# Self-attention, cross-attention and expert block on eight cores: the first head weights split in two transfers, and the last two context tiles moved

### What is the reference?

```python
x = _layernorm(x + _L0_attn_ref(x, wq, wk, wv, wo), axis=-1)     # 8 heads of 128, rope, causal
x = _layernorm(x + _L0_xattn_ref(x, ctx_1024, cos, sin, ...), axis=-1)
x = _layernorm(x + _L0_ffn_ref(x, ...), axis=-1)                 # attention, 16 heads of 8, then 2 of 8 experts

# cross-attention: 16 heads of 64
q = (lat @ Wq)                      # lat, ctx: LayerNorm of latents and of context
k, v = jnp.split(ctx @ Wkv, 2, axis=-1)
k = apply_rope(k, cos[None, None], sin[None, None])
attn = jnp.clip(jnp.einsum('bhnd,bhsd->bhns', q, k) * scale, -11.0, 11.0)
attn = jax.nn.softmax(attn, axis=-1)
out = jnp.einsum('bhns,bhsd->bhnd', attn, v)
return out.transpose(0, 2, 1, 3).reshape(b, n, INNER) @ Wo + bo
```

### Which lines change?

The weights of heads 0 and 1 come in two transfers of 128 KB instead of one of 256 KB, with the transfer of the rope tables between them; `head_rows(0)` waits for the first and `head_rows(1)` for the second. The opening idle products become 7 instead of 5. Key tile (3,1), number 14, moves from before the transposes of the normalised rows to behind them. Value tile (1,3), number 15, moves from behind the transposes into step 0 of the cross-attention, behind the queries of the second group of heads, with its copy behind that group's query copy; its bank changes from 5 to 0, for which it waits until the first queries are copied out.

```diff
--- before.py
+++ after.py
@@ -186,7 +186,7 @@
 
     in_const, in_xT, in_rope, in_ctx, in_vec, in_xtok, in_cs = sems(
         "in_const in_xT in_rope in_ctx in_vec in_xtok in_cs")
-    in_aw = [sem(f"in_aw{c}") for c in range(4)]
+    in_aw = [sem(f"in_aw{c}") for c in range(5)]
     in_xw = [sem(f"in_xw{c}") for c in range(4)]
     in_wvo = [sem(f"in_wvo{g}") for g in range(2)]
     in_late, in_ex, out_done = sems("in_late in_ex out_done")
@@ -276,12 +276,12 @@
     KV = [("key", 0, 0), ("key", 0, 1), ("key", 1, 0), ("key", 1, 1), ("value", 0, 0), ("value", 0, 1),
           ("value", 0, 2), ("key", 2, 0), ("value", 0, 3), ("key", 2, 1), ("value", 1, 0), ("value", 1, 1),
           ("key", 3, 0), ("value", 1, 2), ("key", 3, 1), ("value", 1, 3)]
-    KV_BANK = [2] * 7 + [7, 0, 1, 2, 0, 7, 0, 2, 5]
+    KV_BANK = [2] * 7 + [7, 0, 1, 2, 0, 7, 0, 2, 0]
 
 
     KV_MID = {3: 0, 8: 6, 9: 8}
     KV_END = {3: 1, 4: 2, 5: 3, 6: 4, 7: 5, 8: 7, 9: 9}
-    KV_NORM, KV_LATE = range(10, 15), range(15, 16)
+    KV_NORM, KV_LATE, KV_RING = range(10, 14), range(14, 15), range(15, 16)
 
 
     KV_DVE = [j for j, (kind, n, _) in enumerate(KV) if kind == "key" and n >= 2]
@@ -319,7 +319,7 @@
             slice(XV + 512 * n, XV + 512 * n + 512)
 
 
-    IDLE_START, IDLE_ROPE, IDLE_LN2, IDLE_T, IDLE_S, IDLE_LN3 = 5, 6, 10, 3, 6, 8
+    IDLE_START, IDLE_ROPE, IDLE_LN2, IDLE_T, IDLE_S, IDLE_LN3 = 7, 6, 10, 3, 6, 8
 
 
     COPY_ACT = (0, 1)
@@ -337,8 +337,12 @@
         def _(sp):
             sp.dma_start(xT[:], a["xT"]).then_inc(in_xT, 16)
 
+            def aw_first(u):
+                cs = slice(u * 256, u * 256 + 256)
+                sp.dma_start(aw[:, cs], a["a_w"][0][:, cs]).then_inc(in_aw[u], 16)
+
             def aw_part(c):
-                sp.dma_start(aw[:, c * 512:(c + 1) * 512], a["a_w"][c]).then_inc(in_aw[c], 16)
+                sp.dma_start(aw[:, c * 512:(c + 1) * 512], a["a_w"][c]).then_inc(in_aw[c + 1], 16)
 
             def xw_part(c):
                 cs = slice(c * 512, c * 512 + 512)
@@ -347,8 +351,9 @@
             def wvo_part(g):
                 sp.dma_start(awvo[:, g], a["a_wvo"][g]).then_inc(in_wvo[g], 16)
 
-            aw_part(0)
+            aw_first(0)
             sp.dma_start(a_rope, a["a_rope"]).then_inc(in_rope, 16)
+            aw_first(1)
             sp.dma_start(const[:], a["const"]).then_inc(in_const, 16)
             sp.dma_start(ctx_tok[:], a["ctx_tok"]).then_inc(in_ctx, 16)
             aw_part(1)
@@ -403,8 +408,8 @@
                     pe.wait_ge(a_vsb, 4)
                 elif KV_BANK[j] in (QK, QK + 1):
                     pe.wait_ge(a_rot, AH - 1 + KV_BANK[j] - QK)
-                elif KV_BANK[j] == PT:
-                    pe.wait_ge(a_pT, AH)
+                if j in KV_RING:
+                    pe.wait_ge(x_qT, 2)
                 if KV[j][0] == "key":
                     mm3(pe, bank(KV_BANK[j]), xw_hi[:, ws], xw_lo[:, ws], cT_hi[:], cT_lo[:]).then_inc(x_kv, 1)
                 else:
@@ -445,7 +450,7 @@
             def head_rows(u):
 
                 pe.wait_ge(in_xT, 16)
-                pe.wait_ge(in_aw[u // 2], 16)
+                pe.wait_ge(in_aw[u if u < 2 else u // 2 + 1], 16)
                 wait(pe, a_rot, u - 1)
                 for j in range(2):
                     ws = slice(u * 256 + j * P, u * 256 + j * P + P)
@@ -531,7 +536,6 @@
                 pe.wait_ge(x_ksum, rotated(n))
                 if s == 0:
                     pe.wait_ge(l_res, 1)
-                    drained(KV_LATE[0])
                 wait(pe, x_exp, 2 * s)
                 for c in range(2):
                     ks = slice((2 * j + c) * P, (2 * j + c + 1) * P)
@@ -604,6 +608,8 @@
                     scores(s)
                 if s == 0:
                     queries(1)
+                    for j in KV_RING:
+                        kv_tile(j)
                 if s in (3, 5):
                     denominators((s - 3) // 2)
                 if s == XS:
@@ -846,6 +852,8 @@
                                    ACT.Exp, scale=XD ** -0.5).then_inc(x_exp, 1)
                 if s == 0:
                     queries_copy(1, slice(0, 2))
+                    for j in KV_RING:
+                        kv_out(j)
                 if s in (2, 4):
                     queries_copy(s // 2 + 1, slice(0, 2))
 
```

### What did one profiled run look like?

How to read it: one execution, slowest core, us unless ns; L and a number is a source line. 1 busy time by engine, 2 the same in 40 slices (tenths; PEclk the granted TensorE clock), 3 DMA queues, 4 the chain that set the end, 5 groups by cost and what they waited for, 6 DMA issues and landing times.

```text
span 144.0 us, 3097 instructions; the slowest of 8 cores (140.7 to 144.0 us)
## 1 busy us (share of the span) xinstructions
PE 129.9 (90%) x1175; PEld 94.6 (66%) x1175; DVE 91.4 (64%) x209; ACT 72.8 (51%) x182; POOL 73.7 (51%) x72
## 2 busy tenths in 40 slices
PE   6694999999999998899999999898999798899980
PEld 1533866998888766666557756473746466599980
DVE  1097199999968691368669767466399984143132
ACT  4027337865775365535551550400779884274650
POOL 2037332699999799869879689924000000120001
PEclk9999699999999999999999999999999999999999
DMA  4999999100000189960000000000000000000000
GB/s 112 153 287 292 347 301 322 68 7 2 0 0 0 15 250 305 330 278 1 5 2 5 0 5 0 0 5 0 0 2 0 5 0 2 5 0 0 0 0 18
DMA packets 4926, 11.24 MB, mean 78 GB/s; under 512 B 808, under 2 KB 1584, under 8 KB 4912
## 3 DMA queue, kind: packets, MB, share of 16 engines
q1 hardware_dynamic: 4768, 11.04, 25.2%
q10 hardware_dynamic: 144, 0.01, 0.1%
HBM read 10.98 MB, written 0.07 MB: 77 GB/s over the span
## 4 chain that ended last, share of the span: by engine, by line
PE 51%; DVE 16%; issue 13%; POOL 7%; DMA 7%; SPq 2%; ACT 2%; POOLq 0%; DVEq 0%; ACTq 0%
PE PS L542 7%; DMA arena_a<-in_a_wvo 7%; PE PS L584 6%; PE PS L486 4%; PE PS L597 3%; PE PS L452 3%; POOL kT L1158 3%; POOL kT L1156 3%; DVE xrd L1002 2%; PE PS L657 2%; PE PS L91 2%; DVE arena_x L998 2%; PE PS L92 2%; PE PS L93 2%; PE PS L419 2%
## 5 line engine op out<-in xcount | busy, mean ns | idle before, releaser
L844 ACT ACTIVATE arena_x<-PS 128x1024 f32<-128x1024 f32 x16 | 15.5, 1022 | 17.2 <-PE PS L542 17.2
L998 DVE TENSOR_SCALAR arena_x<-arena_x 128x1024 f32<-128x1024 f32 x16 | 15.6, 997 | 10.7 <-ACT arena_x L844 10.7
L1171 POOL TENSOR_TENSOR arena_a<-arena_a 128x512 f32<-128x512 f32 x8 | 10.2, 1279 | 16.8 <-DVE arena_a L954 16.8
L542 PE MATMUL PS<-qS,kT 32*128 32x256 f32 x256 | 16.1, 387 | 1.4 <-POOL kT L1158 1.0
L584 PE MATMUL PS<-arena_x,xv 128*32 128x256 f32 x256 | 15.4, 381 | 0.4 <-DVE arena_x L998 0.4
L542 PEld LDWEIGHTS PS<-qS,kT 32*128 32x128 f32 x256 | 12.6, 184 | 4.8 <-issue 2.6
L98 PE MATMUL PS<-idle 128*128 128x512 bf16 x41 | 12.0, 438 | 1.3 <-POOL idle L1161 1.3
L584 PEld LDWEIGHTS PS<-arena_x,xv 128*32 128x32 f32 x256 | 8.0, 110 | 6.6 <-DVE arena_x L998 1.5
L452 PE MATMUL PS<-xT,arena_a 128*128 128x256 f32 x32 | 10.7, 475 | 1.3 <-DMA arena_a<-in_a_w 1.2
L1206 POOL TENSOR_TENSOR xs<-arena_x 128x512 f32<-128x512 f32 x8 | 11.3, 1442 | 0.6 <-DVE arena_x L998 0.6
L905 ACT ACTIVATE k_t<-PS,arena_a 128x128 f32<-128x128 f32 x32 | 9.1, 366 | 5.0 <-PE PS L715 5.0
(11 more groups left out here) (181 smaller groups left out, 296.6 us busy)
## 6 DMA issues: line engine op xcount, KB each, us to landing
arena_a<-in_experts SPq DMA_DIRECT2D x8, 514.0 KB, 9.2
arena_a<-in_a_w SPq DMA_DIRECT2D x4, 256.0 KB, 8.0
arena_x<-in_x_w SPq DMA_DIRECT2D x4, 256.0 KB, 9.8
arena_a<-in_a_wvo SPq DMA_DIRECT2D x2, 512.0 KB, 9.9
xwq<-in_x_w SPq DMA_DIRECT2D x1, 512.0 KB
x_wo<-in_x_wo SPq DMA_DIRECT2D x1, 512.0 KB
f_wqk<-in_f_wqk SPq DMA_DIRECT2D x1, 512.0 KB
arena_a<-in_a_rope SPq DMA_DIRECT2D x1, 256.0 KB, 5.7
```

Source lines behind the costliest of these rows:

```text
L542: last = pe.matmul(PS[:, SB + i, c * S:(c + 1) * S], kT[r, n, part, ks], qS[r, n % 2, part * S:(part + 1) * S], start=(part == 0), stop=(p ...
L844: act.activation(xp[:, s % 2, 2 * m:2 * m + 2, :, :].rearrange("p i c n -> p (i c n)"), PS[:, SB + 2 * m:SB + 2 * m + 2, :].rearrange("p a ...
L998: dve.tensor_scalar(p, p, CLIP_LO, CLIP_HI, ALU.max, ALU.min).then_inc(x_clip, 1)
L1171: pool.tensor_tensor(rot[:, k % 2, 0, :], rot[:, k % 2, 0, :], rot[:, k % 2, 1, :], ALU.add)\
```

### How fast was the old version?

| | |
|---|---|
| time before, median of 3 runs | 144.24 us (144.03 to 144.45) |
| profiled execution, its own time | 145.74 us |
| its span, slowest core (core 4) | 144.0 us |
| spans of cores 0 to 7 | 140.9, 141.7, 140.7, 141.7, 144.0, 141.3, 142.5, 142.9 us |
| mean granted TensorE clock, cores 0 to 7 | 0.999, 0.998, 1.000, 1.000, 0.986, 0.995, 1.000, 0.982 |
| granted clock from 14 to 20 us | 0.74 on core 4, 0.72 on core 7, 1.00 on the other six |
| busy on core 4: PE, DVE, POOL, ACT | 129.9, 91.4, 73.7, 72.8 us |
| TensorE busy from 20 to 48 us, core 4 | 27.76 of 28.00 us |
| TensorE busy from 48 to 58 us, core 4 | 8.80 of 10.00 us |

### What was expected?

The start was taken as bound by transfers, the border to the cross-attention as where time is gained: -0.54 for the moves + 0.1 for the split = -0.44, with a little for the clock -0.7, giving 143.5 us, range 142.0 to 144.5.

### Did it help?

Run time went up by 0.53%.

| | before | after |
|---|---|---|
| time, median of 22 runs each | 144.25 us | 145.45 us |
| ratio, 95% interval | | 1.0053 (1.0027 to 1.0079) |
| profiled execution, its own time | 145.74 us | 145.54 us |
| its slowest core's span | 144.0 us | 143.8 us |

What follows compares the result with a forecast made beforehand.

Steps and rivals of the forecast that it cites:

- The start is bound by the transfer of the value and output weights, and an earlier head 0 gains nothing: Start: first value-output product waits for 512 KB until 13.82 us; head 0's rotation about 0.4 us sooner is swallowed.
- The added transfer brings the weights 0.1 us later: Start: the extra descriptor set may push the 512 KB landing by 0 to 0.2 us; counted as +0.1.
- The moved tiles gain 0.54 us: Border to cross-attention: lT's activation 0.33 us sooner, query copy and first scores 0.54 us sooner, reaching the end.
- The further 0.2 us: Border to cross-attention: without value tile (1,3)'s copy ahead, the query copy gains 0.54 us, against 0.33 for lT.
- The moved value tile fits into the idle time of step 0: Cross-attention step 0: the tile's about 0.7 us of TensorE and its copy fit into 1.03 us idle before second scores.
- A little for the clock: Slowest core's start: clock, 0.74 after idling before 13.82 us, may stay up; takes the sum from -0.44 to -0.7.
- The slower case, 145.2 us: Start: split packets or later second head push the 512 KB past 14.8 us, more cores lose clock; about +1, chance 0.17.

### Why was the prediction wrong?

The forecast was 143.5 us and faster; measured were 145.45 us, a ratio of 1.0053 (1.0027 to 1.0079).

**The main cause of the loss is the two idle products added at the opening: they make more cores lose TensorE's clock behind the wait for the first value and output weights.** With the two tile moves and seven opening products but the old transfers the kernel took 1.0054 (1.0017 to 1.0090) of the time before; with the moves and five opening products 0.9972 (0.9936 to 1.0009). Per execution 3.4 of the eight cores had a mean granted clock at or under 0.99 with seven products, 0.55 with five; with the whole change 3.9, before 0.55 to 0.67. The slowest core had such a clock in 17 of 18 executions of the changed kernel, and in 14 of 29 of the kernel before. The time of the launch is that of the slowest core, so a loss that used to strike one core in about every second execution now strikes some core nearly every time.

**How firm this is.** The kernels with seven and with five products ran on different chips, each beside the kernel before, and on the first one's chip the loss shows in the ratio and the count but not in the medians over all executions (145.16 us, 145.29 before). A comparison within one chip agrees: with the split transfers and seven products but without the moves the kernel took 145.54 us, with the split, the moves and five products 144.28 us, and of these 1.26 us the moves are worth 0.4. The split is not the main cause: in the changed kernel with five products 1.3 cores had such a clock, and it took 1.0014 (0.9973 to 1.0055) of the time before. Whether the split has a small part is open: with five products the kernel took 144.28 us with it and 143.49 without, on one chip, but with seven products the ratios were 1.0040 and 1.0054.

**How it comes about.** With seven opening products TensorE works up to 4.49 us instead of 3.63 and idles less before the rows of head 0 (0.70 us against 1.60 on the average of the cores of the changed kernel and of the kernel before). So it reaches 2.4 GHz sooner: the six idle products behind the rows of head 1 took 1.46 to 1.56 us on six of eight cores of the changed kernel, against 2.2 to 2.7 us on five of eight before. The eight profiled executions of these two kernels and of the experiments say the same: where the six started before 9 us, they took 1.6 us or less on 23 of 28 cores with seven opening products, and on 2 of 16 with five. These six were what filled the time until head 0 was rotated. Run faster, they leave up to 1.5 us of idle time before the scores, and then the wait for the weights follows. On core 0 of the changed kernel the two idle times were 1.14 and 2.24 us; the granted clock from 13 to 19 us was 0.73, the value-output product took 2.08 us instead of 1.16, and 36.29 us instead of 34.77 passed until the self-attention was normalised. The fall costs 0.7 to 1.8 us per core. The link through the idle time was tested by filling it: with five more idle products before that wait the changed kernel took 0.9978 (0.9941 to 1.0015), with 0.7 cores per execution at or under 0.99.

The page "TensorE: Matmul & The Clock Gate" of the Trainium skill, section "HAM oscillation — how this bites in real kernels", describes kernels in which waits for transfers let the clock fall to half, so that the work behind them starts slowly. This case's trace agrees: behind the wait of 2.24 us on core 0 the granted clock was 0.73, and the product took 2.08 us instead of 1.16.

**Which cores fall is known only in part.** In the profiled executions of the kernel before, the changed kernel (twice), the moves alone, split and seven products without the moves, seven products without the split, five opening products, and the filled wait there are 64 cores. Of the 47 that idled 1.49 us or less before the weights none lost time behind them. Of the 17 that idled 1.53 us or more thirteen did. Those thirteen had idled 0.31 to 1.55 us before the scores too, twelve of them 0.87 us or more; the four that were spared 0.70 us or less, one of them with 3.00 us before the weights. Whether other things decide as well was not tried. The Trainium skill says on the same page, under "What's actually happening", that the monitor behind the gate runs freely and does not start anew with the kernel, so that the moment of a change of clock varies from run to run. What is seen here, a different set of cores in every execution of one program, is in line with it and does not prove it.

Step by step:

- *The start is bound by the transfer of the value and output weights, and an earlier head 0 gains nothing.* Right: the product that needs them starts at 13.12 us on the average of the cores before and at 13.16 after, while the rotation of head 0 started at 7.10 us instead of 7.38 on the average (0.4 us sooner was forecast).
- *The added transfer brings the weights 0.1 us later.* Neither shown nor excluded, and no run gives a price for it: the product that needs the weights starts at 12.63 us with the split and seven products and at 12.64 with the moves alone, but the cores of one execution lie over 1 us apart.
- *The moved tiles gain 0.54 us.* The direction was right and the size too high: they gained 0.4 us, 93.8 us before and 93.3 to 93.4 after from the first normalised row to the end, on every core. The activation of lT came forward by 0.43 us (0.33 forecast), and everything behind it by the same. The further 0.2 us was to come from the copy of value tile (1,3), which I took to hold up the query copy. It did not: the query copy starts 0.73 us behind the query product in the changed kernel, and 0.74 us in the kernel before (52.67 and 53.41 us). The copy had run in time that the query product needed anyway.
- *The moved value tile fits into the idle time of step 0.* Right: the idle time before the second scores went from 1.03 to 0.34 us. They still start 0.10 us behind the exponentials.
- *A little for the clock, which "may stay up with later idle products": -0.26 us.* This is the step that failed, in sign: by the ratios with seven and five products (1.0054 against 0.9972, both with the moves and the old transfers) the two added products cost about 1.2 us, and by the two times within one chip about 0.9 us. I counted the added products as filling, and did not ask what a sooner clock does to the six products behind them, whose duration is the filling of the next gap.
- *The slower case, 145.2 us, if the weights land past 14.8 us and more cores lose the clock.* Its time nearly came true, and the clock too, but not its condition: the weights did not come later (13.16 us on the average against 13.12); TensorE came to the wait earlier (the scores of head 0 started at 10.85 us against 11.15) and had idled before.

### What carries over to other kernels?

Filler products are measured in number but work by their time: when the clock rises sooner the same number fills little more than half the time (1.46 us against 2.62 for six), so after a change at the start look at the idle time ahead of each wait on every core, not at the count. When the time is that of the slowest of eight cores, count the cores that lose the clock over many executions, as one profile shows only one draw. Time a change to the filling apart from the change that it comes with: here the 0.4 us gained by moving two tiles was hidden by two products put in beside them.

### What was not expected of the hardware?

A clock that falls early can cost nothing. Core 1 of the changed kernel, by windows:

```profile
9.00:13.00 4.00, 2.99 (x11) 1.44 (x9) 3.84 (x15) 1.61 (x4) 2.80 (x4) 0.77 1.00 279
13.00:19.00 6.00, 5.60 (x33) 4.59 (x33) 3.90 (x9) 3.28 (x9) 3.34 (x3) 1.00 1.00 325
```

It was granted a reduced clock before 13 us and has a mean of 0.985, the lowest of all eight. But from 13 us, when its weights were there, the clock was full again, and its span is 141.3 us. So a count of cores by their mean clock counts some that lost no time, and the difference behind the wait (34.77 us against 36.29 on core 0) is the better measure where a trace is at hand.

Nor does the granted clock show the slow start. Core 0 of the kernel before, by windows:

```profile
8.00:14.00 6.00, 5.73 (x25) 3.48 (x24) 5.31 (x17) 2.78 (x8) 3.61 (x4) 1.00 1.02 309
```

It reads 1.00 from 8 to 14 us, and yet the six idle products in this stretch took 2.62 us, where the same six take 1.46 us at 2.4 GHz. The level at the start is read from the duration of a product of known size, not from that column.
